# A four-layer graph network on eight cores: wider layer-0 products, another load order, row sums on TensorE, two split tiles

**Profiler page.** One profiled execution on the slowest core, in us unless ns is written; L12 is line 12 of the kernel. 1 busy time (PEld: TensorE's weight loads), 2 busy tenths in 40 slices (PEclk: granted clock), 3 DMA queues, 4 the chain that ended last, 5 costly groups with the idle time before them and its releaser, 6 DMA issues.

```text
span 109.5 us, 1567 instructions; the slowest of 8 cores (103.6 to 109.5 us)
## 1 busy us (share of the span) xinstructions
PE 99.0 (90%) x484; PEld 70.6 (64%) x484; DVE 72.2 (66%) x228; ACT 52.4 (48%) x122; POOL 52.2 (48%) x68
## 2 busy tenths in 40 slices
PE   5999999999999079999999989999989978999960
PEld 2223466767676065484677868888858856898950
DVE  2380649793529988054678999888873989943071
ACT  0644065899100030137655658755544997661340
POOL 2070139999999935404187684563570060330000
PEclk9999999999999955899999999999999999999999
DMA  2999999999100000000000000000000000000024
GB/s 49 267 253 313 287 363 337 328 292 206 59 0 0 0 0 0 0 0 0 0 3 0 6 0 0 3 0 0 3 0 6 0 0 0 0 0 6 0 73 118
DMA packets 4238, 8.14 MB, mean 74 GB/s; under 512 B 356, under 2 KB 2532, under 8 KB 4230
## 3 DMA queue, kind: packets, MB, share of 16 engines
q1 hardware_dynamic: 4032, 7.80, 24.4%
q10 hardware_dynamic: 198, 0.24, 0.8%
HBM read 7.51 MB, written 0.52 MB: 73 GB/s over the span
## 4 chain that ended last, share of the span: by engine, by line
PE 61%; DVE 17%; DMA 8%; ACT 6%; issue 2%; SPq 2%; POOL 1%
PE acc L236 11%; DMA x<-in_x 8%; PE mlp L347 6%; PE acc L221 6%; PE acc L224 6%; PE acc L222 5%; DVE adjL L711 5%; PE hid L283 4%; PE turn L300 3%; PE turn L337 3%; DVE xn L877 2%; PE acc L255 2%; PE acc L328 2%; PE acc L229 2%; DVE x L820 1%
## 5 line engine op out<-in xcount | busy, mean ns | idle before, releaser
L221 PE MATMUL acc<-adjH,v2H 128*128 128x512 f32 (+1 forms) x46 | 18.3, 397 | 3.4 <-DVE adjL L711 3.3
L224 PE MATMUL acc<-adjH,v2L 128*128 128x512 f32 (+1 forms) x46 | 16.9, 367 | 0.5 <-DVE v2L L881 0.5
L222 PE MATMUL acc<-adjL,v2H 128*128 128x512 f32 (+1 forms) x46 | 16.7, 363 | 0.0
L1068 POOL TENSOR_TENSOR rowsum<-rowsum,raw 128x1024 f32<-128x1024 f32 x6 | 15.3, 2558 | 0.4
L236 PE MATMUL acc<-raw,h 128*128 128x512 f32 x20 | 15.5, 897 | 0.0
L1049 POOL TENSOR_TENSOR rs<-ve,power 128x2 f32<-128x2 f32 (+3 forms) x7 | 6.5, 927 | 16.3 <-DVE ve L972 11.3
L711 DVE TENSOR_TENSOR adjL<-raw,adjH 128x1024 fp32r<-128x1024 f32 x8 | 12.5, 1568 | 0.0
L221 PEld LDWEIGHTS acc<-adjH,v2H 128*128 128x128 f32 x46 | 8.9, 194 | 5.2 <-DVE adjL L711 3.8
L543 ACT ACTIVATE h<-x,sh,rs 128x128 f32<-128x128 f32 x8 | 3.4, 485 | 18.3 <-DVE sh L732 18.3
L224 PEld LDWEIGHTS acc<-adjH,v2L 128*128 128x128 f32 x46 | 8.9, 194 | 2.3 <-DVE v2L L881 0.9
L222 PEld LDWEIGHTS acc<-adjL,v2H 128*128 128x128 f32 x46 | 9.0, 196 | 0.9
(11 more groups left out here) (191 smaller groups left out, 212.7 us busy)
## 6 DMA issues: line engine op xcount, KB each, us to landing
raw<-in_adjT SPq DMA_DIRECT2D x8, 512.0 KB, 14.1
w<-in_w SPq DMA_DIRECT2D x2, 640.0 KB, 9.8
rows<-in_rows SPq DMA_DIRECT2D x1, 512.0 KB, 17.8
out<-w SPq DMA_DIRECT2D x4, 128.0 KB, 1.9
weights<-in_weights SPq DMA_DIRECT2D x1, 448.0 KB, 19.1
x<-in_x SPq DMA_DIRECT2D x1, 256.0 KB, 5.1
w<-in_L_gnn_W SPq DMA_DIRECT2D x1, 256.0 KB, 16.5
x<-in_x SPq DMA_DIRECT2D x1, 192.0 KB, 3.9
```

Of the source, the lines that this page charges most:

```text
L221: mm(dst, sH, mH, start=start, stop=False)
L222: mm(dst, sH, mL, start=False, stop=False)
L224: return mm(dst, sL, mH, start=False, stop=stop)
L1068: gp.tensor_tensor(rowsum[:, :], first, raw[:, j, :], ALU.add).then_inc(summed, 1)
```

**Old kernel.**

| | us |
|---|---|
| time, median of 3 runs (lowest, highest) | 112.09 (111.47, 112.09) |
| the profiled execution | 111.35 |
| its span, on the slowest core (core 3) | 109.5 |
| spans of the eight cores | 107.1, 105.4, 105.2, 109.5, 104.0, 108.9, 105.1, 103.6 |
| start of the loop's first transpose (line 337), the same cores | 49.70, 47.91, 47.89, 52.16, 46.75, 51.56, 47.75, 46.26 |
| TensorE busy, core 3 | 99.0 (90%), 484 matmuls |
| VectorE, ScalarE, GpSimd busy | 72.2, 52.4, 52.2 |

**Computes.**

```python
h = relu(layernorm(x)); x = x + L0(h, adj)   # small graph convolutions on nodes 0..24 only
h = relu(layernorm(x)); x = x + L1(h, adj)   # agg = eps*h + adj@h; silu(rmsnorm(agg@W1+b1)) @ W2 + b2
h = relu(layernorm(x)); x = x + L2(h, adj)   # layernorm, normalised Laplacian, two products, softplus
h = relu(layernorm(x)); x = x + L3(h, adj)   # relu(D^-1/2 adj D^-1/2 (h@W.T + b))

# L0, for each of five groups g of the 25 nodes (two such convolutions, then a weighted sum over g)
A = adj[g][:, g] + I;  norm = dinv[:, None] * A * dinv[None, :]
out = relu(norm @ (x @ W[g]) + b[g])         # W1: 128 -> 256, W2: 256 -> 128

# L2 needs both degrees, L3 the second of them
d_out = adj.sum(1); d_in = adj.sum(2)        # column sums and row sums
```

**Change tried.** Layer 0: `gts` becomes block-diagonal, 128 x 5 x 125 with zeros outside the block (cleared by GpSimd), written by five small multiplications in place of one, so that each of the ten products streams 125 columns; the order of `h10` follows. The degree product streams 128 columns in place of 5, the two b2 products contract 32 rows in place of 1, epsilon is spread over 128 columns (and VectorE needs one operation in place of two), and there are four zero products ahead of the gather in place of two. The ten products no longer alternate with layer 1's: tile 1 comes ahead of them, tile 2 after `layer0_support`, tiles 3, 4, 5 after `layer0_spread`. SP loads all of x and adj tile 1 ahead of `w10`. Tiles 6 and 7 are split, 4 and 5 are float32. GpSimd's additions go; `onesR` times both halves of the split tiles gives the row sums, 32 products of 512 columns, which ScalarE copies to SBUF and TensorE turns with eight transposes; degrees are made in two halves. The six zero products behind `hidden(1)` and the twelve of the loop go. `v2_high` and `v2_low` come one step later in their lists, and `a2_tile(0, ...)` too.

```diff
-SPLIT = [4, 5, 6]
-HIGHS = [1, 4, 5, 6, 2, 3, 7, 0]
-LOWS = [1, 4, 5, 6, 2, 0, 3, 7]
+SPLIT = [6, 7]
+LOWS = [1, 2, 3, 6, 7, 4, 5, 0]
# SP
+            x_rows([0]).then_inc(x_late, 16)
+            tile(1)
             sp_.dma_start(w0[:, 0:G0 * E0], t_in["w10"]).then_inc(w10_in, 16)
-            tile(1)
-            x_rows([0]).then_inc(x_late, 16)
# TensorE
-                mm(mlp[0:N0, 0:G0], a0[:, :], member, ...)
+                mm(mlp[0:N0, 0:P], a0[:, :], in0[0:N0, at_member:at_member + P], ...)
-                    last = mm(hid[1][:, i * N0:(i + 1) * N0], w10[:, g, c * P:(c + 1) * P], gts[:, g, :],
+                    last = mm(hid[1][:, c * G0 * N0:(c + 1) * G0 * N0], w10[:, g, c * P:(c + 1) * P], gts[:, g, :],
+            def row_sums(g, tiles):
+                for j in tiles:
+                    pe.wait_ge(lo_ready, LOWS.index(j) + 1)
+                    mm(acc2[g][:, :], onesR[:, :], half(adjH[:, j, :], g), start=j == LOWS[0], stop=False)
+                    last = mm(acc2[g][:, :], onesR[:, :], half(adjL[:, j, :], g), start=False, stop=j == LOWS[-1])
+                if tiles[-1] == LOWS[-1]:
+                    last.then_inc(rs_mm, 1)
+            def row_turn(g):
+                pe.wait_ge(rs_copied, g + 1)
+                for k in range(HB):
+                    last = nc.tensor.transpose(blk(acc2[g], k), blk(rowsum, g * HB + k), ident[:, :])
+                last.then_inc(rs_turn, 1)
-            zeros(2, turn)
+            zeros(4, turn)
             layer0_gather()
-            a1_part(1, 0)
-            layer0_hidden(range(0, 3))
...
+            a1_tile(1)
+            layer0_hidden(range(G0 * C0))
...
             layer0_support()
-            a1_tile(3)
+            a1_tile(2)
             layer0_spread()
+            for j in (3, 4, 5):
+                a1_tile(j)
             for j in SPLIT:
                 a1_split(j)
...
-            row_sums()
+            row_sums(0, LOWS[0:3])
             hidden(0)
             hidden(1)
-            zeros(6, acc1[0])
+            row_sums(0, LOWS[3:6])
             for s in range(1, NB):
                 hidden_turn(s - 1)
                 if s + 1 < NB:
                     hidden(s + 1)
                 if 4 <= s < NB - 1:
-                    a2_tile(0, s - 4)
+                    if s > 4:
+                        a2_tile(0, s - 5)
                     xn_turn(s - 4)
-                if s < 4:
-                    zeros(4, acc1[0])
+                if s == 1:
+                    row_sums(0, LOWS[6:8])
+                if s == 2:
+                    row_sums(1, LOWS[0:3])
+                    row_turn(0)
+                if s == 3:
+                    row_sums(1, LOWS[3:8])
+                if s == 4:
+                    row_turn(1)
...
             hidden_turn(NB - 1)
+            a2_tile(0, 2)
             a2_tile(0, 3)
# ScalarE, step s of its loop, behind square(s + 1)
-                if s >= 3:
-                    v2_high(s - 3)
+                if s == 2:
+                    row_copy(0)
+                if s == 4:
+                    row_copy(1)
+                if s >= 4:
+                    v2_high(s - 4)
...
+            v2_high(NB - 1)      # behind step s = 10, which ends with self_copy(2)
# VectorE
-            v.tensor_tensor(gts[:]..., gts[:]..., hid[0][:, 0:G0 * N0], ALU.mult).then_inc(l0_gts, 1)
+            for g in range(G0):
+                c = slice(g * N0, (g + 1) * N0)
+                last = v.tensor_tensor(gts[:, g, c], gsc[:, c], hid[0][:, c], ALU.mult)
...
-                if 1 <= k < 3:
-                    split_lo(LOWS[5 + k])
+                if k == 2:
+                    row_degrees(0)
...
-                if k >= 2:
-                    v2_low(k - 2)
+                if k >= 3:
+                    v2_low(k - 3)
...
+            v2_low(NB - 2)       # behind iteration k = 8, which ends with layer2_scale(7), the last xn
             v2_low(NB - 1)
# GpSimd
-            for i, j in enumerate(ORDER[1:]):
...
-                gp.tensor_tensor(rowsum[:, :], first, raw[:, j, :], ALU.add).then_inc(summed, 1)
+                if k == 1:
+                    degrees(slice(0, HB), 2)
+                if k == 3:
+                    degrees(slice(HB, NB), 3)
```

More of the change, by code:

```diff
@@ L130, in build @@
         r0, h0 = sb("r0", [N0, D]), sb("h0", [N0, D])
-        gts, h10 = sb("gts", [P, G0, N0]), sb("h10", [P, G0 * C0, N0])
+        gts, gsc, h10 = sb("gts", [P, G0, G0 * N0]), sb("gsc", [P, G0 * N0]), sb("h10", [P, G0 * C0, N0])
         s20, o0 = sb("s20", [N0, G0, D]), sb("o0", [N0, G0 + 1, D])
-        x_late = sem("x_late")
+        x_late, gts_cleared = sem("x_late"), sem("gts_cleared")
         in0_in, x_in, w10_in, w20_in, small_in = (sem(s) for s in ("in0_in", "x_in", "w10_in", "w20_in", "small_in"))
@@ L299, in layer0_support @@
                     for c in range(C0):
-                        last = mm(dst, h10[:, g * C0 + c, :], w20[:, g, c, :], start=c == 0, stop=c == C0 - 1)
+                        last = mm(dst, h10[:, c * G0 + g, :], w20[:, g, c, :], start=c == 0, stop=c == C0 - 1)
                 last.then_inc(l0_s2, 1)
@@ L417, in output_turn @@
                 last.then_inc(o_mm, 1)
+            at_member = sum(FIELDS[s] for s in ("x", "adj", "eye", "pairs"))
             at_b2 = sum(FIELDS[s] for s in ("x", "adj", "eye", "pairs", "member", "fusion"))
@@ L615, in _ @@
                 a(blk(h1H, k), blk(h1, k), ACT.Copy).then_inc(h1_hi, 1)
-            for j in HIGHS[:4]:
+            for j in ORDER[:3]:
                 split_hi(j)
@@ L619, in _ @@
             a(b1hi[:, :], b1in[:, :], ACT.Copy).then_inc(w1_hi, 1)
-            for j in HIGHS[4:]:
+            for j in ORDER[3:]:
                 split_hi(j)
@@ L643, in _, with row_copy @@
             silu(0)
+            def row_copy(g):
+                act.wait_ge(rs_mm, g + 1)
+                a(half(rowsum, g), acc2[g][:, :], ACT.Copy).then_inc(rs_copied, 1)
             for s in range(1, NB + 3):
@@ L804, in _ @@
                 h1_low(k)
+            split_lo(1)
             dve.wait_ge(l0_c1, 1)
@@ L841, in _ @@
             dve.wait_ge(hi_ready, NB)
-            degrees(slice(NB, 2 * NB), 0)
+            degrees(slice(NB, 2 * NB), 0, -1.0)
             split_lo(0)
@@ L894, in weigh, with row_degrees @@
                 v.tensor_tensor(u[s % 2][:, :], hid[s % 2][:, :], wrms, ALU.mult).then_inc(weighted, 1)
+            def row_degrees(g):
+                c = slice(g * HB, (g + 1) * HB)
+                dve.wait_ge(rs_turn, g + 1)
+                v.tensor_copy(deg[:, c], by_block(acc2[g][:, :])[:, :, 0]).then_inc(deg_own, 1)
+                degrees(c, 2 * g + 2, 1.0)
             weigh(0)
@@ L898, in _ @@
             v.tensor_tensor(by_block(xb[:, :]), by_block(x[:, :]), over(b2bc, NB), ALU.add).then_inc(xb_done, 1)
-            dve.wait_ge(rs_mm, 1)
-            for g in range(2):
-                last = v.tensor_copy(deg[:, g * HB:(g + 1) * HB], by_block(acc2[g][:, :])[:, :, 0])
-            last.then_inc(deg_own, 1)
             v.tensor_tensor(wsum[:, :], wself, wneigh, ALU.add).then_inc(wsum_done, 1)
-            degrees(slice(0, NB), 2)
             weigh(2)
@@ L1051, in _ @@
             gp.memset(b1in[:, :], 0.0).then_inc(b1_cleared, 1)
+            gp.memset(gts[:], 0.0).then_inc(gts_cleared, 1)
             pool.wait_ge(const_ready, 1)
```

85 lines of the change are left out of this document (35 added, 50 removed).

**Effect.** Faster: a run takes 4.5% less time than it did.

The changed kernel takes **106.13 us** (median of 4 runs, 104.67 to 106.39) against 111.78 for the kernel before in the same comparison (110.79 to 112.09): ratio 0.955, 95% interval 0.946 to 0.963. Forecast were 106.5 us and a range of 102.8 to 109.8. The profiled execution took 106.39 us, its slowest core 104.6 of them.

What follows compares the result with a forecast made beforehand. TensorE was taken to bound the kernel, with half-rate stretches and a 3.33 us wait for `adjL`. Front -10.8, loop +3.5, late `a2_tile` +0.7 and tail +1.4 gave -5.2: 106.1, stated as 106.5 us, range 102.8 to 109.8.

Steps and rivals of the forecast that it cites:

- Gather by 12.9: Front, on a core that begins slow: the gather ends at 12.9 us, where it ended by 11.85 before.
- The clock by 18.7: Front: TensorE's clock rises 3.1 to 5.8 us after wide products begin, at 16.0 to 18.7; 18.7 taken for the slowest core.
- Tile 7 just hidden: Front behind the spread: VectorE's 6.4 us of work just fits before tile 7's split at 6.6; being late costs up to 1.2.
- hidden(0) at 37.8, first transpose at 41.4: End of the front: `hidden(0)` starts at 37.8 us, not 48.55; the loop's first transpose at 41.4, not 52.2; 10.8 us gained.
- the 7.0 us counted at the spread: Front: layer 0's spread ends at 25.7 us where it ended at 32.66 before, a gain of 7.0 us.
- The loop, +3.5: Loop to the end of s=4: row sums replacing zero products, and waits for ScalarE's copies, cost 3.5 us.
- The tail, +1.4: Tail: `v2_low(6)` behind the last `xn` and `self_copy(2)` ahead of `v2_high(7)` start `a2_tile(0, 7)` at 83.7, not 82.21.
- The median: Whole kernel: the sum gave 106.1 us against the profiled 111.35; 106.5 was forecast, as the median of before lay 0.7 higher.
- Rival A: At s=4 and in the tail: the clock falls again while TensorE stands or transposes, costing 2.7 us: 109; chance 0.2.
- Rival B: Whole kernel: waits are shorter than thought and the clock rises early: 103 us; chance 0.16.
- C: Front: the clock rises no earlier than before, at 27.7 us, costing 4.5: 110.6; chance 0.07.
- D: Front: the clock rises but falls back under layer 0's support and spread, slow until past 31.4 us: 112.5; chance 0.05.

Runs made afterwards that it cites:

- e2: The changed kernel with GpSimd's seven additions put back, `row_copy` waiting for them and their result unused: 117.89 us, ratio 1.059.
- e6: The changed kernel with the old tail order, `v2_high(7)` ahead of the last self copy and `v2_low(6)` ahead of the last `xn`: 106.03 us.
- e8: The changed kernel with row copies ahead of sT, the old tail order, `db` behind the last `v2L`, and `adjL` of 7 ahead of `b1R`: 103.05 us.
- e10: The changed kernel with 25-column products alternating with tiles 1 and 2 again, tile 3 between support and spread: 113.13 us, ratio 1.018.
- e11: The kernel before without GpSimd's seven additions, its degrees then those of tile 1 alone: 107.53 us, ratio 0.966.
- e3: The changed kernel with the old order of loads (`w10`, tile 1, x of tile 0): 107.5 us, ratio 0.967.
- e7: The changed kernel with GpSimd's `db` moved behind the last `v2L`: 106.54 us, ratio 0.966.
- e9: The kernel before with only block-diagonal `gts` and 125-column products, old alternation, loads and additions kept: 108.12 us, ratio 0.971.

**Why the prediction came out as it did.**

By its own steps, on core 5, which began slow:

- **Gather by 12.9:** tile 1 began at 13.80. Its input landed later (degrees at 5.22, not 4.71), the degrees took 0.15 more than I had, epsilon 0.2 more than "about as before". 0.9 us late.
- **The clock by 18.7:** it rose near 16.9, 3.1 us behind tile 1's start, at the low end of what was read before. Core 3 had the other end (ten products in 3.50 us, eleven of their instructions slow: near 16.4, 5.8 behind its tile 1), but started earlier. No core of the profiled execution joined the late start with the late rise, as the sum does, and the spans of the three other executions (104.4 at most) show none. That is chance: e2, e6 and e8 have such cores, with first transposes at 42.6 to 43.2 where the additions are out, and 43.2 with the changed kernel's 62.8 behind it would be some 106 us on such a core, an estimate. So this miss and the one above cancel by luck: the spread ends at 25.6, its end was forecast at 25.7.
- **Tile 7 just hidden:** a wait of 0.23. GpSimd's root took 1.54 us beside an `adjL` and VectorE stood 0.54 for it, which the sum didn't have:

```profile
28.92 1.54 POOL L1081 TENSOR_TENSOR rs<-ve,power 128x1 f32<-128x1 f32 x1 [15.64 <-DVE ve L748]
```

- **hidden(0) at 37.8, first transpose at 41.4:** 38.32 and 41.83. Beside the wait at tile 7, the six row-sum products took 1.77 us (36.55 to 38.32) and not the 1.3 of the sum. The front gained 10.3, forecast 10.8.
- **What carried the front:** of the 7.0 us counted at the spread, tile 3 and four `eps_tile` (1.8 and 0.9) were only moved behind it, and the sum adds them again there. e10 sizes the stream itself: 6.4 of the 10.3. The additions were read as one wait and the slow stretch behind it (3.3 and 2.7); that the root for tile 0 stands behind them was left out. With the stream's gain in place they are worth some 10 (e2), without it 4.3 (e11). The sum came out near since it took both away at once; for either part alone it would have missed. The load order was a precondition at no price; e3 gives 1.4.
- **The loop, +3.5:** +3.2 (13.28 to 16.47 from the first to the fifth turn). Each step came 0.06 to 0.15 us shorter than summed; the largest miss is s=4, whose wait was 1.32 in place of 1.7, as ScalarE's copy ended 2.9 us after the turn's start and not 3.15. With the `a2_tile` put off, 4.15 against 4.2.
- **The tail, +1.4:** +1.3 (its own terms add up to 1.5). The waits are at `v2_high(6)`, 0.61, `v2L` behind the last `xn`, 0.20, and `v2_high(7)` behind the self copy, 0.65. The first of them the sum didn't have; e7 shows that it binds next once `xn` is short.
- **The median:** the sum gave 106.1 and 0.4 were added for it; it came at 106.13, the profiled execution at 106.39.
- **Rival A** did not come: behind the 1.32 us of waiting and the transposes at s=4 eight instructions of `second` take 1.06 us as ever, on core 5 at 57.41, the granted clock is 1.00 there and in the tail, and all eight cores need the same time behind the first transpose. Rival B came in half (the early rise, without the short waits). C and D not at all: no core was slow in support.

**What to carry to other kernels.**

An engine off the critical path has two prices: what it slows beside it, and what is queued behind it. The second grows as the critical path gets shorter, so look for it before a front is made faster: e9's fastest core reached the spread 3.4 us earlier and the first transpose 0.2.

Work moved to the busiest engine has two prices, and they are worth telling apart: its own time, where it is more than the padding that it replaces (2.4 us here), and the waits of its hand-overs, which order can take back (1.8 us by the place of two copies in ScalarE's queue, 1.65 by the order of operations in the tail). With a fixed remainder behind a landmark such as the first transpose, changes of half a microsecond can be read that the median can't show.

**What the runs showed that I had not expected.**

- **The clock of a core moves more than once in the front.** On core 7 of the changed kernel the gather goes fast and tile 1 in 1.98 us; on core 0 the products were fast from 5.4 us (two zero products 0.60, granted clock 1.00) and tile 1 is slow again, 3.78 at 0.50. A core that is fast all through tile 1 hardly wins by it (first transpose at 38.30, against 38.37 on core 4 with tile 1 in 3.35 us): core 7 then waits 1.44 us for `h10`, as VectorE has `adjL` of 1 ahead of it:

```profile
16.70 1.91 PE L301 MATMUL turn<-w,h 128*25 128x128 f32 x16 [1.44 <-DVE h L831]
```

- **One long operation beside another stretches both ways.** GpSimd's root for tile 0 takes 1.54 us beside an `adjL` in the changed kernel and 0.57 alone in e2.
- **ScalarE stands 2.41 us at `v2_high(0)`** in the changed kernel for the degrees' result and holds sT back; TensorE had an `a2_tile` to do meanwhile and lost nothing.
